# Projection weights of a scan kernel: float32 loads with VectorE rounding in place of casting transfers

### Which function is being tuned?

```
x = x + mamba(layernorm(x))        # in_proj 1024 -> 4384, causal conv of 4 taps, scan over 4096 tokens
x = x + rwkv_ffn(layernorm(x))     # W_r, W_k, W_v: 1024 x 1024 each
x = x + attention(layernorm(x))    # 16 heads of 64, RoPE, causal
x = x + rwkv_ffn(layernorm(x))     # the same weights again

def mamba(x):
    z, xBC, dt = split(x @ in_proj_w, [2048, 2304, 32])
    xBC = silu(causal_conv4(xBC) + conv_b)
    dt = softplus(dt + dt_bias)
    state = state * exp(A * dt_t) + (x_t * dt_t) B_t      # for each token and each of 32 heads
    y_t = state C_t
    g = (y + D * x_part) * silu(z)
    return (g * rsqrt(mean(g ** 2) + eps) * norm_w) @ out_proj_w
```

### What does the change do?

Stage 0 no longer issues the casts of win_l and wout_l. In stage A the first 34 turns load their column block in float32 (512 KB each) into a staging tile (wst, which shares its memory with the gate tile g, not used before the scan), VectorE rounds it into winm, and SyncE stores the rounded block (256 KB) to winb_h, from which the later 238 turns load as before. out_proj is loaded in 16 pieces of 512 KB of float32 during the first 8 scan steps of block 0, and VectorE rounds it with the multiplication by norm_w that it did in place before. The six casting transfers of later weights are issued one by one at scan steps 8, 24, 40, 56, 72 and 88 of 128. The transposed tiles of stage 0 are gathered four at a time in SBUF and stored to HBM by one transfer of 1 MB with rows of 1024 B, where there were four of 256 KB with rows of 256 B.

```diff
-        if 2 <= j < 34:
-            i = j - 2
-            e.wait_ge(c.z0.xns.sem, i + 1)
-            e.dma_start(xn_h[:, :, i * 128:(i + 1) * 128],
-                        c.xns[:, (i % 4) * DM:(i % 4 + 1) * DM]).then_inc(s["st%d" % (i % 4)], 16)
+        if 5 <= j < 34 and (j - 2) % 4 == 3:
+            g = (j - 2) // 4
+            e.wait_ge(c.z0.xns.sem, 4 * g + 4)
+            e.dma_start(xn_h[:, :, g * MEGA:(g + 1) * MEGA],
+                        c.xns[:, (g % 2) * 4096:(g % 2 + 1) * 4096]).then_inc(s["st%d" % (g % 2)], 16)
...
     e.dma_start(c.wdt_sb, c.win_l[34]).then_inc(s["wdt"], 16)
-    for i, (m, n) in enumerate(WIN_PARTS):
-        e.dma_start(c.winb_h[m:m + n], c.win_l[m:m + n]).then_inc(s["win%d" % i], 16)
-    e.dma_start(c.woutb, c.wout_l).then_inc(s["wout"], 16)
 
...
-            if i >= 4:
-                e.wait_ge(s["st%d" % (i % 4)], 16 * (i // 4))
-                e.wait_ge(c.z0.dtmm.sem, i - 3)
-            c.z0.xns.up(e.copy(c.xns[:, (i % 4) * DM:(i % 4 + 1) * DM],
-                               pb["T1" if i % 2 == 0 else "T2"][:, 0:1024]))
+            g, q = i // 4, i % 4
+            if g >= 2:
+                e.wait_ge(s["st%d" % (g % 2)], 16 * (g // 2))
+                e.wait_ge(c.z0.dtmm.sem, 4 * (g - 1))
+            c.z0.xns.up(e.copy(
+                bass.AP(c.xns.tensor, c.xns.offset + (g % 2) * 4096 + q * 128,
+                        [list(c.xns.ap[0]), [512, NCH], [1, 128]]),
+                v3(pb["T1" if i % 2 == 0 else "T2"], NCH)))
...
+    c.wst = c.g.bitcast(F32)
...
+NG = 34
+
+
+def winm(c, i):
+    return c.winm[:, (i % 4) * DM:(i % 4 + 1) * DM]
+
+
+def wst(c, i):
+    return c.wst[:, (i % 4) * DM:(i % 4 + 1) * DM]
...
+def turns(n):
+
+    m, c2 = n // 16, n % 16
+    kinds = (["B"] if c2 == 0 else ["C"] if c2 == 1 else []) + ["x", "z"]
+    return [IP_TURN[kind, m if kind in "BC" else n] for kind in kinds]
+
+
+def sp_a_weights0(c, e, i):
+
+    s = c.s
+    if i >= 0:
+        e.wait_ge(c.a.wc.sem, i + 1)
+        e.dma_start(c.winb_h[IP_SEQ[i][2]], winm(c, i)).then_inc(s["wb%d" % (i % 4)], 16)
+    if i + 4 < NG:
+        e.dma_start(wst(c, i + 4), c.win_l[IP_SEQ[i + 4][2]]).then_inc(s["wf%d" % (i % 4)], 16)
+
+
 def sp_a_weights(c, e, n):
     s = c.s
-    m, c2 = n // 16, n % 16
-    kinds = (["B"] if c2 == 0 else ["C"] if c2 == 1 else []) + ["x", "z"]
-    for kind in kinds:
-        i = IP_TURN[kind, m if kind in "BC" else n]
-        col = IP_SEQ[i][2]
-        if m == 0 and i in WIN_AT:
-            e.wait_ge(s["win%d" % WIN_AT[i]], 16)
-        if i >= 4:
-            e.wait_ge(c.a.ip.sem, i - 3)
-        e.dma_start(c.winm[:, (i % 4) * DM:(i % 4 + 1) * DM],
-                    c.winb_h[col]).then_inc(s["aw%d" % (i % 4)], 16)
+    for i in turns(n):
+        if i < NG:
+            sp_a_weights0(c, e, i)
+            continue
+        if i == NG:
+            for b in range(4):
+                e.wait_ge(s["wb%d" % b], 16 * len(range(b, NG, 4)))
+        e.wait_ge(c.a.ip.sem, i - 3)
+        e.dma_start(winm(c, i), c.winb_h[IP_SEQ[i][2]]).then_inc(s["aw%d" % (i % 4)], 16)
+
+
+def sp_a_wout(c, e, j):
+
+    if j >= 2:
+        e.wait_ge(c.a.wo.sem, j - 1)
+    e.dma_start(c.xrt[:, (j % 2) * DM:(j % 2 + 1) * DM],
+                c.wout_l[:, j * DM:(j + 1) * DM]).then_inc(c.s["wo%d" % (j % 2)], 16)
 
 
...
+    for i in range(-4, 0):
+        sp_a_weights0(c, e, i)
...
+            if m == 0 and c2 < 8:
+                sp_a_wout(c, e, 2 * c2)
+                sp_a_wout(c, e, 2 * c2 + 1)
...
-    e.dma_start(c.wkb_h, c.wk_l).then_inc(s["wffn"], 16)
-    e.dma_start(c.wrb_h, c.wr_l).then_inc(s["wffn"], 16)
-    e.dma_start(c.wfb_h, c.wf_l).then_inc(s["wffn"], 16)
-    e.dma_start(c.wqkb_h, c.wqk_l).then_inc(s["wqkv"], 16)
-    e.dma_start(c.wvb_h, c.wv_l).then_inc(s["wqkv"], 16)
-    e.dma_start(c.wpb_h, c.wproj_l).then_inc(s["wqkv"], 16)
+    later = {8: ("wffn", c.wkb_h, c.wk_l), 24: ("wffn", c.wrb_h, c.wr_l), 40: ("wffn", c.wfb_h, c.wf_l),
+             56: ("wqkv", c.wpb_h, c.wproj_l), 72: ("wqkv", c.wqkb_h, c.wqk_l),
+             88: ("wqkv", c.wvb_h, c.wv_l)}
...
+        if i in later:
+            sem, dst, src = later[i]
+            e.dma_start(dst, src).then_inc(s[sem], 16)
...
-    e.wait_ge(s["aw%d" % (i % 4)], 16 * (i // 4 + 1))
+    if i < NG:
+        e.wait_ge(c.a.wc.sem, i + 1)
+    else:
+        e.wait_ge(s["aw%d" % (i % 4)], 16 * len(range(NG + (i - NG) % 4, i + 1, 4)))
...
+def dve_a_wc(c, e, i):
+
+    e.wait_ge(c.s["wf%d" % (i % 4)], 16 * (i // 4 + 1))
+    if i >= 4:
+        e.wait_ge(c.a.ip.sem, i - 3)
+        e.wait_ge(c.s["wb%d" % (i % 4)], 16 * (i // 4))
+    c.a.wc.up(e.tensor_copy(winm(c, i), wst(c, i)))
...
+    for k in turns(0):
+        dve_a_wc(c, e, k)
...
-        if m == 0:
-            if c2 == 0:
-                e.wait_ge(s["wout"], 16)
-            wsl = c.woutb[:, c2 * 1024:(c2 + 1) * 1024]
-            own.up(e.tensor_scalar(wsl, wsl, c.normw_sb[:, c2:c2 + 1], None, ALU.mult))
+        if m == 0 and c2 < 8:
+            for j in (2 * c2, 2 * c2 + 1):
+                e.wait_ge(s["wo%d" % (j % 2)], 16 * (j // 2 + 1))
+                c.a.wo.up(e.tensor_scalar(c.woutb[:, j * 1024:(j + 1) * 1024],
+                                          c.xrt[:, (j % 2) * DM:(j % 2 + 1) * DM],
+                                          c.normw_sb[:, j:j + 1], None, ALU.mult))
...
+        if m == -1 and n + 1 < 16:
+            for k in turns(n + 1):
+                dve_a_wc(c, e, k)
```

More of the change, by code:

```diff
@@ L179, in build_core_program @@
     c.act_own = Sig(nc, "act_own")
-    signals_x(c)
     stW = ExitStack()
@@ L202, in build_core_program @@
     stW.close()
[L203 to L206, removed]
+    release(c, ("z0", "a"), ("c0", "g0", "wdt", "tab0", "tab1", "part0", "part1", "an", "at", "ar0", "ar1", "as0",
+                             "as1", "st0", "st1", "wo0", "wo1")
+            + tuple("%s%d" % (n, b) for n in ("xt", "aw", "wf", "wb") for b in range(4)))
     with ExitStack() as st:
@@ L243, in tiles_0 @@
     c.xnt = al("xnt0", [128, 4 * DM], BF16)
-    c.xns = al("xns", [128, 4 * DM], BF16)
+    c.xns = al("xns", [128, 2 * NCH * 512], BF16)
     c.st0 = al("st0", [128, 4 * 12], F32)
@@ L253, in tiles_0 @@
     c.tab0 = al("tab0", [128, 2 * 384], F32)
[L257 to L262, removed]
 def signals_0(c):
@@ L268, in signals_0 @@
         c.s[n] = nc.alloc_semaphore(n)
-    for b in range(4):
-        for n in ("xt", "st"):
-            c.s["%s%d" % (n, b)] = nc.alloc_semaphore("%s%d" % (n, b))
+    for n in ("xt0", "xt1", "xt2", "xt3", "st0", "st1"):
+        c.s[n] = nc.alloc_semaphore(n)
     c.z0 = signals(nc, "z0", "tpn dtmm mv rstd xn xns A one u abs e1 ln mx dt a cum cumn lnd "
@@ L303, in sp_0 @@
             e.dma_start(c.tab_h[g], c.tab0[:, (g % 2) * 384:(g % 2 + 1) * 384]).then_inc(s["tab%d" % (g % 2)], 16)
-    for b in range(4):
-        e.wait_ge(s["st%d" % b], 16 * 8)
     for b in range(2):
+        e.wait_ge(s["st%d" % b], 16 * 4)
         e.wait_ge(s["part%d" % b], 16 * 4)
@@ L316, in pool_0 @@
     e.dma_start(c.wdt_sb, c.win_l[34]).then_inc(s["wdt"], 16)
-    for i, (m, n) in enumerate(WIN_PARTS):
-        e.dma_start(c.winb_h[m:m + n], c.win_l[m:m + n]).then_inc(s["win%d" % i], 16)
-    e.dma_start(c.woutb, c.wout_l).then_inc(s["wout"], 16)
 def pe_0_dt(c, e, j):
     g, q = j // 4, j % 4
-    xn_s = c.xns[:, q * DM:(q + 1) * DM]
+    xn_s = c.xns[:, (g % 2) * 4096:(g % 2 + 1) * 4096]
     e.wait_ge(c.z0.xns.sem, j + 1)
@@ L330, in pe_0_dt @@
         ins = e.matmul(c.pb["CD"[g % 2]][32 * q:32 * q + 32, 0:128],
-                       c.wdt_sb[:, kc * 128:kc * 128 + 32], xn_s[:, kc * 128:(kc + 1) * 128],
+                       c.wdt_sb[:, kc * 128:kc * 128 + 32], xn_s[:, kc * 512 + q * 128:kc * 512 + (q + 1) * 128],
                        start=(kc == 0), stop=(kc == 7), tile_position=(0, 32 * q))
@@ L554, in signals_a @@
     nc = c.nc
-    for n in ("an", "aw0", "aw1", "aw2", "aw3", "at", "ar0", "ar1", "as0", "as1", "wffn", "wqkv"):
+    for n in ("an", "at", "ar0", "ar1", "as0", "as1", "wffn", "wqkv", "wo0", "wo1"):
         c.s[n] = nc.alloc_semaphore(n)
+    for b in range(4):
+        for n in ("aw", "wf", "wb"):
+            c.s["%s%d" % (n, b)] = nc.alloc_semaphore("%s%d" % (n, b))
     c.a = signals(nc, "a",
-        "const ip xev z cvm conv bcv xT U Xt BTm BT Gmm Gm D E M int tY st tmp S sb Y gate "
+        "const wo wc ip xev z cvm conv bcv xT U Xt BTm BT Gmm Gm D E M int tY st tmp S sb Y gate "
         "gram gd ss ln rs out res zero")
@@ L578 @@
 IP_TURN, IP_SEQ = ip_order()
-WIN_AT = {0: 0, IP_TURN["x", 0]: 1, IP_TURN["z", 0]: 2, IP_TURN["x", 8]: 3, IP_TURN["z", 8]: 4}
+NG = 34
[3 more added lines that the diff above has]
+    return c.wst[:, (i % 4) * DM:(i % 4 + 1) * DM]
 XEV = {}
@@ L653, in sp_a_x @@
         e.wait_ge(c.s["as%d" % b], 16 * (n // 2))
+    else:
+        e.wait_ge(c.a.wo.sem, 16)
     e.dma_start(c.xrt[:, b * DM:(b + 1) * DM],
@@ L731, in pe_a_ip @@
```

(2 more changed lines are left out.)

### What does the profiler show before the change?

The page is one execution under the profiler, slowest core; times in us unless marked ns, Lnnn a source line. Parts: engine busy times, 40 slices in busy tenths (PEclk is TensorE's granted clock), DMA queues, the critical chain, the costliest instruction groups (busy, mean ns, idle before and its releaser), DMA issues. The chain is left out here.

```text
span 4758.7 us, 71871 instructions; the slowest of 8 cores (4744.0 to 4758.7 us)
## 1 busy us (share of the span) xinstructions
PE 3784.6 (80%) x22122; PEld 1634.8 (34%) x22122; DVE 2060.9 (43%) x3591; ACT 2132.2 (45%) x2702; POOL 275.2 (6%) x363
## 2 busy tenths in 40 slices
PE   0321898988989889778887778898989899899996
PEld 0210444444444444333333223333333333333332
DVE  0540343333433334346664545656464433533324
ACT  0320342343423434212221234465767687787881
POOL 0000010000100001100000101100000000000000
PEclk9975999999989999879888889999999999999997
DMA  9568312222122221031123334463545434334334
GB/s 123 145 136 108 94 59 81 83 70 79 59 81 87 67 79 59 36 115 74 73 75 123 126 111 149 130 202 119 197 133 184 144 125 160 123 130 153 116 118 151
DMA packets 211623, 532.41 MB, mean 112 GB/s; under 512 B 61920, under 2 KB 77408, under 8 KB 199392
## 3 DMA queue, kind: packets, MB, share of 16 engines
q1 hardware_dynamic: 173072, 371.41, 23.4%
q0 software_dynamic: 19760, 80.90, 8.4%
q10 hardware_dynamic: 18432, 75.51, 5.0%
HBM read 462.86 MB, written 119.28 MB: 122 GB/s over the span
## 5 line engine op out<-in xcount | busy, mean ns | idle before, releaser
L1935 ACT ACTIVATE pt<-pEF,ebias 128x1024 bf16<-128x1024 f32 x576 | 616.5, 1070 | 603.4 <-PE pEF L1811 346.4
L1935 ACT ACTIVATE pt<-pCD,ebias 128x1024 bf16<-128x1024 f32 (+1 forms) x576 | 586.1, 1018 | 0.1
L731 PE MATMUL pA<-xnb,winm 128*128 128x512 bf16 x1152 | 310.3, 418 | 203.8 <-DMA winm<-winb_h 182.4
L1837 PE MATMUL pA<-pt,vb 128*64 128x512 bf16 (+3 forms) x2304 | 440.6, 381 | 5.6 <-DVE yraw L2085 2.3
L1843 PE MATMUL pB<-pt,ones 128*64 128x512 bf16 (+3 forms) x2304 | 423.6, 369 | 0.0
L1749 PE MATMUL pT<-xn,wsm 128*128 128x512 bf16 x1024 | 268.6, 398 | 57.1 <-DVE t L2010 51.6
L938 ACT ACTIVATE M<-pCD 128x1024 bf16<-128x1024 f32 x128 | 131.1, 1024 | 406.3 <-PE pCD L801 405.8
L1811 PE MATMUL pEF<-q,kb 64*128 64x512 bf16 (+1 forms) x1152 | 223.1, 383 | 57.8 <-DMA vb<-vh 45.3
L731 PE MATMUL pB<-xnb,winm 128*128 128x512 bf16 x1024 | 245.9, 383 | 0.2
L1811 PE MATMUL pCD<-q,kb 64*128 64x512 bf16 (+2 forms) x1152 | 213.0, 364 | 29.2 <-ACT pt L1935 25.4
L2091 DVE RECIPROCAL den<-den 128x256 f32<-128x256 f32 x128 | 220.1, 1735 | 30.2 <-ACT den L1922 30.0
(11 more groups left out here) (217 smaller groups left out, 6371.1 us busy)
## 6 DMA issues: line engine op xcount, KB each, us to landing
winm<-winb_h SPq DMA_DIRECT2D x272, 256.0 KB, 2.6
xa<-x SPq DMA_DIRECT2D x64, 512.0 KB, 5.8
wsm<-wqkb_h SPq DMA_DIRECT2D x128, 256.0 KB, 3.2
xb<-x SPq DMA_DIRECT2D x64, 512.0 KB, 7.9
wbg<-wpb_h SPq DMA_DIRECT2D x18, 1024.0 KB, 6.8
xtm<-x SPq DMA_DIRECT2D x32, 512.0 KB, 4.2
xrt<-x SPq DMA_DIRECT2D x32, 512.0 KB, 3.5
x<-xrt SPq DMA_DIRECT2D x32, 512.0 KB, 2.7
```

What stands on the lines that cost most here:

```text
L731: ins = e.matmul(bank[:, 0:512], c.winm[:, (i % 4) * DM + kc * 128:(i % 4) * DM + (kc + 1) * 128], c.xnb[:, kc * 512:(kc + 1) * 512], star ...
L1837: e.matmul(c.pb["A"][64 * half:64 * half + 64, off:512], c.vb[:, slot + kt * 128 + 64 * half:slot + kt * 128 + 64 * half + 64], c.pt[:, pt ...
L1935: c.f.exp.up(e.activation(out, banks, AF.Exp, bias=c.ebias[:, 1:2], scale=0.125))
```

### How fast was the old version?

| what | value |
|---|---|
| time before, median of 3 runs | 4769.33 us (4759.49 to 5001.32) |
| the profiled execution's own time | 4760.23 us |
| its span on the slowest core (core 3) | 4758.7 us |
| TensorE matmul busy, share of the span | 3784.6 us, 80% |
| VectorE busy | 2060.9 us, 43% |
| ScalarE busy | 2132.2 us, 45% |
| mean granted TensorE clock, all cores | 0.923 to 0.927 of full speed |
| DMA bytes moved, mean rate | 532.41 MB, 112 GB/s |
| software queue (q0): its packets, MB and share of 16 engines | 19760, 80.90 MB, 8.4% |

### What was predicted before the run?

Transfers, not TensorE, were taken to bound the first 460 us of a 4759 us span. Gains of 109, 30 and 120 (259 us) against losses of 35 and 45 (80 us): 4769 - 259 + 80 = 4590 us, range 4520 to 4660.

### Did it help?

Faster: a run takes 4.3% less time than it did.

The changed kernel takes 0.957 times the time of before (95% interval 0.955 to 0.959); its profiled execution took 4553.83 us, with a span of 4552.3 us on the slowest core (core 2), against 4758.7 us.

A forecast was written before the change was run, and what follows sets the result against it.

The forecast's parts named there:

- Start of stage 0: First transpose, at 126 us behind the input casts: without casts ahead, stage 0 should start near 17 us, gaining 109 us.
- Wait at the start of stage A: TensorE's 147 us idle before the first projection: becomes some 27 us (diagonal matrices on VectorE, barrier, three casts), gaining 120 us.
- Stage 0 itself: Its 183 us, paced by loads and stores on one SyncE queue: one longer-row store per four tiles gives about 153, gaining 30.
- Loading the first 34 blocks in float32: First 34 turns of weights, 512 KB in and 256 KB out each: about 130 us at 200 GB/s, charged 35 us.
- Casts in the scan: Later casts in the scan starve weight loads: five stall about 5 us each, the long one about 20, 45 us lost.

### Why was the prediction right, and where its terms were off?

**What made the kernel faster.** The kernel's weights are rounded to bfloat16 on the way by transfers that GpSimd issues. While such casting transfers run, the loads of the other queues hardly advance (0.18 MB in 105 us, beside 11.47 MB of casts), and before the change TensorE waited for that twice: the first transpose came at 126 us, and after stage 0 it idled 147.35 us. After the change these are 17.96 us and 21.83 us, 108 and 126 us less. The price is 27.5 us in the scan, where the remaining casts now lie. The span was 4758.7 us before and is 4552.3 us after.

That each half of the change lifts its own wait was shown by doing one alone. With only the later casts spread over the scan, stage 0 still began at 126 us while the wait at stage A fell to 21.85 us, and the span was 4658.0 us. With the projection weights loaded in float32 but all later casts issued at once, the wait at stage A was 149.12 us and the span 4661.9 us. The two gains, 100.7 and 96.8 us, add to 197.5 of the 206.4 us. In the second of these kernels the wait ended with the block of tokens, which landed 143.9 us after its issue where 5.4 us is usual, some 2 us behind the last cast: the load was held back by the casts, not by a copy that it needed.

**Start of stage 0, forecast 109 us: 108.1 measured.** The reading was that the last small constant, which took 69.3 us to land, stood behind the casts. It lands in 5.7 us without them.

**Wait at the start of stage A, forecast down to 27 us: 21.83 measured.** What remains is mostly VectorE's building of diagonal matrices (17.9 of the 21.83 us), which the long wait had hidden; in the kernel with spread casts alone they end the wait by name (21.85 us, released by dskip).

**Stage 0 itself, forecast 30 us shorter: 3.5 measured.** This step failed. The forecast took one store of longer rows for four tiles as a quicker way through SyncE's queue, but SyncE issues in order, and the one store waits for the fourth tile to be transposed, with the loads of the next tiles behind it: between 20 and 150 us SyncE stood 67.4 us in that wait. TensorE, which before waited 2 to 6 us at nearly every tile, waits 8 to 9 us once and about 5.5 us once in every four, which is no less in sum. Issued from ScalarE's queue instead, the same store let stage 0 take 143.5 us, not 179.4. So the 30 us were there, and the position of the store in the queue kept them, not the width of its rows.

**Loading the first 34 blocks in float32, forecast 35 us of loss: none measured.** From first projection to first matmul on the state it takes 69.2 us, 69.1 before. The rate of 200 GB/s that the forecast took, with no row beside it, was too low. The profile by stretch (us of the stretch; busy us and instructions of TensorE, its weight loads, VectorE, ScalarE and GpSimd; granted clock; busy share of the DMA engines; GB/s) shows it. During the casts, before:

```profile
350.00:400.00 50.00, 0.00 (x0) 0.00 (x0) 0.00 (x0) 0.00 (x0) 0.00 (x0) 0.50 1.00 111
```

and during the float32 loads and rounded stores, after:

```profile
250.00:300.00 50.00, 48.29 (x255) 22.91 (x256) 31.15 (x66) 18.82 (x35) 1.04 (x1) 1.00 0.96 320
```

At nearly the same busy share the plain transfers move 320 GB/s. The 111 of the casts count what they write: a cast of eight column blocks is listed with 2048 KB, while the plain load of one lists 512 KB. In float32 read they make 222 GB/s. For one column block that is, by estimate, 2.4 us of all the engines as a cast (256 KB at 111) and 2.5 us as a load and a rounded store (768 KB at 320). So the new way is not quicker for the DMA engines; it gains because it runs beside TensorE's work. VectorE, with its 34 roundings of 0.685 us each, is busy for 31 of these 50 us, TensorE for 48: the loads keep pace with TensorE.

**Casts in the scan, forecast 45 us of loss: 27.5 measured.** The forecast had one long cast that stalls about 20 us (by its own figures, 37.5 less some 13, it would be 24) and five that stall about 5 us each, because four buffers of weights bridge some 13 us. The long one, 38.5 us to landing, stalled TensorE 16.69 us; cut into two of 19.0 us, it stalled 3.08 us, and at most 1.47 us on the other seven cores. Four of the others made no wait for weights above 0.72 us, so a cast of 20 us still lets some loads through or meets buffers that are full; the forecast that it stops them wholly was too strict. The first one costs more: the scan of block 0 takes 172.5 us from the first projection beside it to its first output matmul, where 162.8 was the time before. During that cast VectorE waits 11.26 us for a piece of out_proj, and TensorE 10.50 us for VectorE. With the later casts issued at once, no cast in block 0, it takes 164.4 us with the same pieces, and with these pieces absent and the cast present 162.7 us; the loss comes where both meet. Moved by 8 steps, behind the pieces, the cast made a wait for weights on the slowest core (172.8 us), but over the eight cores the median fell from 169.4 to 165.2 us, and on no core did TensorE wait for VectorE in that place any more. The forecast priced each cast by the weight loads alone; this one's price was mostly a load that VectorE waits for.

**How the casts hold other loads.** Between 335 and 440 us before, while the six casts ran, the packets, MB and share of the engines of the software queue (q0) and of SyncE's (q1) were:

```profile
q0 software_dynamic: 430, 11.47, 98.5%
q1 hardware_dynamic: 430, 0.18, 1.0%
```

As many packets of either queue, but on average 27 KB in one and 0.4 KB in the other. With float32 loads and the six casts at once it was 485 and 484 packets in 120 us, 13.27 and 0.65 MB; in stage 0 before, from 10 to 60 us, 225 and 232, the latter with 0.01 MB of small constants. As these counts read, the loads are not shut out but get one packet for one of the casts, and theirs are small.

The Trainium skill (DMA: Bandwidth & Descriptors, section Queues, rings and completion order) says that a DMA engine takes turns between its queues and changes only at the end of a packet of many descriptors. By that rule a load is held for a cast's packet at each of its own, not shut out. The traces agree: the counts are nearly one for one, a 1 MB load issued ahead of all six casts landed only with the last (143.9 us after its issue, the last cast 137.8 us after its own), and casts of 20 us in the scan mostly passed unnoticed. No run here shows the order of single packets.

The errors of the terms lean both ways (26 us less gained in stage 0; 35 us and 17 us less lost), and that they partly cancel is luck: the forecast of 4590 us came out 36 us above the profiled execution's 4553.83, 27 us of it by these terms and 9 because it counted from a median of 4769 us and not from the profiled execution before.

### What carries over to other kernels?

A burst of transfers that also convert their data can fill the DMA engines and hold the small loads of other queues up for as long as it runs; look for it where a tiny constant takes tens of microseconds to land. Load in the wide type and round on an engine that has idle time, or keep each conversion shorter than the prefetch bridges, and away from loads that a busy engine waits for. When several transfers share one issuing engine, a merged store that stands ahead of the next loads and waits for its last piece can take back what merging gave (3.5 us gained here, 39.5 from another queue). And read more than the slowest core: here it hid that moving a cast had helped.

### What was not expected of the hardware?

The software queue and SyncE's moved as many packets each while casts ran (430 and 430), so a queue's share of the bytes went by the size of its packets. At a busy share of 1.00 the casts wrote 111 GB/s, reading float32 at twice that, while plain loads and stores moved 320 GB/s at 0.96.

The granted TensorE clock in stage 0 was 0.57 to 0.61 from 50 us on after the change, near its lower level (0.50, 1.2 GHz), and 1.00 (2.4 GHz) from 100 to 300 us before, though TensorE did much the same there, 20 of 50 us busy or less:

```profile
50.00:100.00 50.00, 19.73 (x155) 15.62 (x154) 28.35 (x68) 16.97 (x40) 0.00 (x0) 0.61 0.43 142
100.00:150.00 50.00, 18.30 (x148) 14.31 (x145) 27.27 (x66) 18.50 (x45) 0.00 (x0) 0.57 0.52 166
```

It cost nothing here: eight transposes took 1.01 us in both kernels, and TensorE was idle for more than half of stage 0 in either.
